# Barriers without a drain, a normalisation moved to ScalarE, and one matrix product folded into another, in a four-layer graph network

## The chip, the cores and the metric

The kernel runs on one core of a Trainium2 chip. The metric is the device time of one execution in microseconds. A core has five engines that run side by side and wait for each other through semaphores: TensorE (PE in the profile, its weight loads PEld), VectorE (DVE), ScalarE (ACT), GpSimd (POOL) and SyncE (SP), which here only issues DMAs. GpSimd issues the indirect DMAs: gathers and scatters of rows by an index.

## The reference

Four graph layers with a pre-normalisation over a graph of 50,000 nodes with 64 features and 25,000 edges sorted by destination. All in fp32; biases are inputs.

```python
def _layernorm(x): return (x - mean(x)) / sqrt(var(x) + 1e-5)

# layer 0: messages by a two-layer network, summed per destination, then an update network
h = maximum(_layernorm(x), 0)
m = relu(concat(h[src], h[dst], edge_attr) @ w_m1 + b_m1) @ w_m2 + b_m2
agg = segment_sum(m, dst)
x = x + h + relu(concat(h, agg) @ w_u1 + b_u1) @ w_u2 + b_u2
# layer 1: one of 32 matrices per edge type, mean per destination, and a self product
h = maximum(_layernorm(x), 0)
x = x + segment_sum(h[src] @ W[type], dst) / max(degree, 1) + h @ w_self + bias
# layer 2: attention by cosine similarity, softmax over the edges of one source
# layer 3: message h[src] @ W3.T + b3, mean per destination, relu, layernorm, gamma, beta
```

## The kernel before

The program is six blocks one behind another: `prepare`, `dense`, `layer0`, `layer1`, `layer2`, `layer3`. In each block every engine has its own list of instructions, written out by hand with semaphore waits; at the end of each `nc.Block()` all engines meet at a barrier (lines 339, 759, 1009, 1284, 1508 and 1789), where each drains its queue first.

`prepare` sorts if it must (here not), makes index columns, counts of edges per destination, flags that say whether an edge has the destination of the edge before it (`same`, broadcast to 128 partitions by one 6.3 MB load), and loads the weights. SyncE's last instructions there store two small arrays (lines 421 and 422) and wait for all that is under way.

`dense` computes layers 0 and 1 for all nodes as if they had no edges, 49 groups of 1024 nodes, and writes two tables. Meanwhile GpSimd gathers x for both ends of the edges of the first `EARLY` = 37 groups of edges, eight gathers a group.

The edge stages work on 49 groups of 512 edges (four tiles of 128). A group passes the engines in rounds: in round r an engine does a first part for group r, a second for group r - 1 and so on, so that several groups are under way. `rounds` writes the first and the last rounds out and runs the middle as a loop over pairs of rounds; `unrolled` writes all of them out. Buffers are mostly double (`g.buf`).

`layer0`, for group g: VectorE centres and scales the rows of both ends (`cen`); TensorE turns them (lines 1196 and 1198), ScalarE copies them to `ht` and `at`; TensorE multiplies by w_m1 (1222, 1223), ScalarE makes `hid` (relu with bias, 1161), TensorE multiplies by w_m2 (1236), ScalarE makes `msg` (1171); VectorE runs a scan over the 512 edges that adds up the messages of one destination (1065, `agg`); TensorE multiplies by the update matrix (1215, 1216), ScalarE makes `ut`, TensorE multiplies by w_u2; VectorE adds (`x1`, 1087), GpSimd scatters the rows of each destination's last edge (676), four scatters a group. A second normalisation and a self product for layer 1 follow. TensorE's order in a round is: turn g = r - 1, turn h1 of r - 4, update product of r - 2, message product of r - 1, self product of r - 4, w_m2 product of r - 1, w_u2 product of r - 2. GpSimd also gathers the groups that `dense` left over: three tiles in each of the first three rounds, then one tile (two gathers) a round until `LATE_TILES` = 48 tiles are in. SyncE loads attributes and clears a table.

`layer1`, for group g: GpSimd gathers the source rows of the table; VectorE sums them (1333), centres (1337), ScalarE squares (1393), VectorE sums the squares (1343), ScalarE takes the root (1397), VectorE inverts (1366) and scales with the relu (136, by `scale_rows`), ScalarE copies the result beside itself (1399), TensorE turns it (1440). ScalarE makes three shifted copies of the edge types (1389). VectorE makes four masks of 128x2048 (1322), each of which picks the edges of eight types; TensorE multiplies each by eight matrices in pairs (1417), adding up in PSUM; VectorE scans (1351), TensorE turns back (1429), VectorE scales by the degree and adds (1360, 1370), GpSimd scatters. A mask may overwrite its buffer when the products of the mask before last are done, and the first mask of a group waits for the turned rows:

```python
                    if n == 0:
                        vec.wait_ge(types_in[g.buf], (g.half + 1) * 16)
                        vec.wait_ge(types_shifted, (g.n + 1) * (WIDE - 1))
                        vec.wait_ge(turned, g.n + 1)
```

TensorE turns group r's rows between the products of masks 2 and 3 of group r - 1.

Of the kernel before, what the change touches and what calls it, by code (L numbers as in the profile page):

```python
# [12 lines left out]
P = 128  # L13
NODES = 50000
EDGES = 25000
D = 64
# [37 lines left out]
EARLY = 37  # L54
# [91 lines left out]
def build(nc, x, src, dst, attr, etype, w_m1, b_m1, w_m2, b_m2, w_u1, b_u1, w_u2, b_u2,  # L146
# [18 lines left out]
    k.more_row = nc.dram_tensor("more_row", [SLOTS], BF16)  # L165
    k.rel_rows = nc.dram_tensor("rel_rows", [RELS, D * D], F32)
# [6 lines left out]
    with ExitStack() as ctx:  # L173
# [11 lines left out]
        k.pe_wait, k.pool_wait, k.act_wait = sem("pe_wait"), sem("pool_wait"), sem("act_wait")  # L185
# [26 lines left out]
        k.wm2 = sb("wm2", [P, H])  # L212
        k.wu1x = sb("wu1x", [P, H])
        k.wu1a = sb("wu1a", [P, H])
# [5 lines left out]
        k.bm2 = sb("bm2", [P, 1])  # L220
# [18 lines left out]
def prepare(nc, k):  # L239

    with ExitStack() as ctx:
# [28 lines left out]
        scat = sb("scat", [ROWS, 2, P])  # L270
        falls = sb("falls", [ROWS, 2 * P])
# [45 lines left out]
        flipped = sem("flipped")  # L317
        rows_out = sem("rows_out")
# [14 lines left out]
        STEPS = SLOTS // COUNT_CHUNK * 2 + 7  # L333
        wide = k.slots[:, 0:SLOTS]
# [4 lines left out]
        with nc.Block() as block:  # L339
            @block.sync  # L340
            def _(sp):
# [26 lines left out]
                         (k.wm2[:, :], k.w_m2[:, :]), (k.wu1x[0:D, :], k.w_u1[0:D, :]),  # L368
                         (k.wu1x[D:P, :], k.w_u1[0:D, :]), (k.wu1a[:, :], k.w_u1[D:D + H, :]),
                         (k.wu2[:, :], k.w_u2[:, :]), (k.wself[0:D, 0:D], k.w_self[:, :]),  # L370
                         (k.wself[D:P, D:P], k.w_self[:, :]), (k.w3[:, :], k.w3_t[:, :]),
                         (k.bm1[:, :], k.b_m1.unsqueeze(1)), (k.bm2[:, :], k.b_m2.unsqueeze(1)),
# [50 lines left out]
                sp.wait_ge(rows_out, 64)  # L423
                sp.wait_ge(weights_in, 16 * len(loads))
# [30 lines left out]
            def _(pe):  # L455
# [32 lines left out]
                pe.wait_ge(rel_copied, 8)  # L488
                pe.wait_ge(idx_ready, 7)
# [21 lines left out]
            def _(vec):  # L511
# [126 lines left out]
                vec.tensor_copy(k.halves[D:P, :], k.ident[D:P, D:P]).then_inc(arrays_v, 1)  # L638
                vec.wait_ge(turned, 17)
# [81 lines left out]
def dense(nc, k):  # L721
# [5 lines left out]
    with ExitStack() as ctx:  # L727
# [31 lines left out]
        with nc.Block() as block:  # L759
# [198 lines left out]
def layer0(nc, k):  # L958
# [5 lines left out]
    with ExitStack() as ctx:  # L964
# [16 lines left out]
        hid = sb("l0_hid", [H, GS])  # L981
        msg = sb("l0_msg", [H, 2, GS])
# [12 lines left out]
        m1_done, hid_done, m2_done, msg_done = sem("l0_m1"), sem("l0_hid_done"), sem("l0_m2"), sem("l0_msg_done")  # L995
# [13 lines left out]
        with nc.Block() as block:  # L1009
            @block.sync  # L1010
            def _(sp):
# [8 lines left out]

                sp.wait_ge(zeroed, 1)
                rounds(sp, EG, 0, step)
# [21 lines left out]
            def _(vec):  # L1044
                vec.memset(zeros[:, :, :], 0.0).then_inc(zeroed, 1)

                def step(r):
# [11 lines left out]
                    if g.within(EG):  # L1059
                        vec.wait_ge(msg_done, g.n + 1)  # L1060
# [61 lines left out]
            def _(act):  # L1122
                def step(r):
# [33 lines left out]
                    if g.within(EG):  # L1157
                        act.wait_ge(m1_done, g.n + 1)
                        if g.from_first():
                            act.wait_ge(m2_done, g.n)  # L1160
# [6 lines left out]
                    if g.within(EG):  # L1167
                        act.wait_ge(m2_done, g.n + 1)
                        if g.from_second():
                            act.wait_ge(scanned, (g - 2).n + 1)  # L1170
# [835 lines left out]
```

## Time and profile before

| | us |
|---|---|
| median of 3 runs (lowest, highest) | 2894.01 (2891.28, 2904.08) |
| the profiled execution's own time | 2900.17 |
| its span, first to last instruction | 2898.5 |
| busy: PE, DVE, ACT, POOL | 1942.6, 2246.8, 892.4, 2009.8 |
| mean granted TensorE clock | 0.736 of full |

The stages run from 0 to 70 us (`prepare`), to 479 (`dense`), to 924 (`layer0`), to 1586 (`layer1`), to 2249 (`layer2`) and to 2898 (`layer3`). An engine that is busy for most of the span need not be the bound of every stage, so the rows below are cut by stage. Times are us unless marked ns; "idle before" is the time for which an engine had nothing to do ahead of a group's instructions, with what ended it. SPq, POOLq and the like are the sequencers, which wait, branch, drain and issue DMAs.

### The profile page before, as it was taken

Reading aid. Unit: us, or ns where it says so; the run is one execution under the profiler, and the core shown is the slowest. Engines: PE = TensorE matmul, PEld = TensorE weight load, DVE = VectorE, ACT = ScalarE, POOL = GpSimd, SP = SyncE. Lnnn points to the kernel's source line nnn. Section 1 sums busy time; section 2 is a strip of 40 time slices with the busy share of each in tenths; the row PEclk is TensorE's granted clock in tenths of the full one; section 3 lists DMA queues with packets and bytes.
Section 4 is the critical chain, followed back from the end, with each engine's and each line's share of the span. In section 5 each row is a group of like instructions: output and inputs, shape, how many; then the busy total and the mean of one; then the engine's idle time right before and its main releaser. Section 6 shows DMA issues by size and latency. Waiting matters only on the chain. (4 is left out here: it accounts for less than half of the span.)

```text
span 2898.5 us, 35201 instructions
## 1 busy us (share of the span) xinstructions
PE 1942.6 (67%) x8621; PEld 1177.3 (41%) x8621; DVE 2246.8 (78%) x4626; ACT 892.4 (31%) x1872; POOL 2009.8 (69%) x1778
## 2 busy tenths in 40 slices
PE   2788886999995777777774677777776344666200
PEld 1566654444442222222221577676675122333100
DVE  2899996888885999999996888888886799888300
ACT  0455453555553122121220333333333112222100
POOL 0777774777765566565554688888886777788787
PEclk9988887999997999999998555555555555555555
DMA  5344443222221111111110233433433664122222
GB/s 176 106 130 124 124 130 82 54 63 60 66 58 40 35 34 38 35 40 40 37 40 20 46 48 44 48 46 45 48 44 33 230 230 143 22 8 12 14 15 14
DMA packets 186554, 189.80 MB, mean 65 GB/s; under 512 B 115137, under 2 KB 125641, under 8 KB 186205
## 3 DMA queue, kind: packets, MB, share of 16 engines
q0 software_dynamic: 100352, 52.39, 15.2%
q1 hardware_dynamic: 86137, 136.78, 15.1%
q14 instruction: 53, 0.43, 0.0%
q8 instruction: 12, 0.20, 0.0%
HBM read 115.05 MB, written 83.20 MB: 68 GB/s over the span
## 5 line engine op out<-in xcount | busy, mean ns | idle before, releaser
L1417 PE MATMUL bank<-l_z,l_wrel 128*64 128x512 f32 x1568 | 395.2, 626 | 135.8 <-DVE l_z L1322 135.8
L1322 DVE SCALAR_TENSOR_TENSOR l_z<-l_types,relcol,bank 128x2048 f32<-128x2048 f32 x196 | 458.1, 2338 | 11.6 <-PE bank L1440 10.7
L1714 PE MATMUL bank<-l_v,l_equal 128*128 128x65 f32 x1568 | 346.0, 418 | 50.3 <-DVE l_equal L1580 26.6
L1552 POOL DMA_INDIRECT sum_table<-l_sums,l_add_ring x196 | 310.3, 1583 | 84.4 <-issue 58.2
L1714 PEld LDWEIGHTS bank<-l_v,l_equal 128*128 128x128 f32 x1568 | 338.2, 332 | 68.1 <-issue 68.1
L676 POOL DMA_INDIRECT out_dram<-slots,last_idx x196 | 306.3, 1563 | 66.4 <-issue 63.7
L676 POOL DMA_INDIRECT x_table<-slots,last_idx x196 | 194.8, 994 | 210.6 <-DVE slots L1370 161.9
L671 POOL DMA_INDIRECT slots<-in_x_dram,src_idx x196 | 206.8, 1055 | 156.2 <-issue 127.8
L676 POOL DMA_INDIRECT x_table<-l_x,last_idx x196 | 202.2, 1032 | 93.6 <-issue 55.2
L671 POOL DMA_INDIRECT slots<-sum_table,src_back x196 | 206.8, 1055 | 70.6 <-issue 53.9
L1417 PEld LDWEIGHTS bank<-l_z,l_wrel 128*64 128x64 f32 x1568 | 97.7, 139 | 358.5 <-DVE l_z L1322 234.0
L671 POOL DMA_INDIRECT slots<-x_table,src_back x196 | 200.4, 1023 | 59.6 <-issue 56.8
L1956 PE MATMUL bank<-flip,l_h 128*64 128x128 f32 x392 | 95.0, 424 | 213.7 <-DVE l_h L136 213.7
L671 POOL DMA_INDIRECT slots<-x_table,src_idx x196 | 189.1, 965 | 69.3 <-issue 58.2
L671 POOL DMA_INDIRECT slots<-in_x_dram,dst_idx x196 | 190.1, 970 | 63.5 <-issue 59.0
L1956 PEld LDWEIGHTS bank<-flip,l_h 128*64 128x64 f32 x392 | 76.8, 224 | 293.0 <-issue 293.0
L1735 PE MATMUL bank<-flip,l_h 128*64 128x128 f32 x392 | 95.0, 423 | 140.9 <-DVE l_h L136 140.9
L1389 ACT ACTIVATE l_types<-l_types 128x512 f32<-128x512 f32 x147 | 81.8, 619 | 269.7 <-DMA l_types<-type_row 269.7
L1735 PEld LDWEIGHTS bank<-flip,l_h 128*64 128x64 f32 x392 | 76.8, 223 | 148.6 <-issue 148.6
L1674 ACT ACTIVATE l_h_squares<-bank 128x256 f32<-128x256 f32 x49 | 18.8, 383 | 325.3 <-DVE l_prod L1618 325.3
L951 PEld LDWEIGHTS bank<-wu,ut 128*128 128x128 f32 x784 | 110.8, 218 | 1.4
L951 PE MATMUL bank<-wu,ut 128*128 128x64 f32 x784 | 108.5, 299 | 0.0
(273 smaller groups left out, 4356.6 us busy)
## 6 DMA issues: line engine op xcount, KB each, us to landing
x_table<-res SPq DMA_DIRECT2D x96, 256.0 KB
sum_table<-l_zeros SPq DMA_DIRECT2D x49, 292.5 KB
l_types<-type_row SPq DMA_DIRECT2D x49, 256.0 KB, 3.4
l_key_row<-src_row SPq DMA_DIRECT2D x49, 256.0 KB, 3.9
l_node_sums<-sum_table SPq DMA_DIRECT2D x16, 780.0 KB, 6.4
rows<-in_x_dram SPq DMA_DIRECT2D x48, 256.0 KB
l_outs<-x_table SPq DMA_DIRECT2D x16, 768.0 KB, 8.2
out_dram<-l_outs SPq DMA_DIRECT2D x16, 768.0 KB, 4.0
```

Source lines behind the costliest of these rows:

```text
L671: return pool.indirect_dma_start(to, None, table[:, :], bass.IndirectOffsetOnAxis(ap=index, axis=0))
L676: return pool.indirect_dma_start(table[:, :], bass.IndirectOffsetOnAxis(ap=index, axis=0), frm, None, bounds_check=NODES - 1, oob_is_err=F ...
L951: mm = pe.matmul(k.bank[6][0:NP, j * D:(j + 1) * D], ut[:, j % 2, at:at + NP], k.wu2[:, :], start=False, stop=True, skip_group_check=True)
L1322: vec.scalar_tensor_tensor(out=z[:, n % 2], in0=types[:, g.buf], scalar=k.relcol[:, n * WIDE:n * WIDE + 1], in1=k.bank[g.buf][:, :].unsque ...
L1389: act.activation(types[:, g.buf, n, :], types[:, g.buf, 0, :], ACT.Copy, bias=float(-2 * n)).then_inc(types_shifted, 1)
L1417: pe.matmul(k.bank[3 + g.buf][at:at + D, :], wrel[:, n, :], z[:, n // WIDE % 2, n % WIDE, :], start=n < 2, stop=n >= PAIRS - 2).then_inc(z ...
L1552: pool.indirect_dma_start(k.sum_table[:, :], bass.IndirectOffsetOnAxis(ap=add_ring[:, g.buf, t:t + 1], axis=0), sums[:, g.buf, t, :], None ...
L1674: act.activation(h_squares[:, 1], h_dst(g), ACT.Square).then_inc(h_sq_done, 1)
L1714: mm = pe.matmul(k.bank[5 * g.buf][:, t * (D + 1):(t + 1) * (D + 1)], equal[:, u, t * P:(t + 1) * P], v[:, u, :], start=u == 0, stop=u == ...
L1735: mm = pe.matmul(k.bank[1 + g.buf][0:D, at:at + P], h[:, g.buf, t, 1, :], k.flip[:, :], start=True, stop=True, skip_group_check=True)
L1956: mm = pe.matmul(k.bank[0][0:D, t * P:(t + 1) * P], h[:, g.buf, t, :], k.flip[:, :], start=True, stop=True, skip_group_check=True)
```

## The change

Three things. All six blocks get `no_gpsimd_drain=True`: at their barriers GpSimd's queue isn't drained. In layer 0 the second message product is linear and the scan only adds, so w_m2 is folded into the update matrix's lower part (`wmu` = w_m2 @ w_u1[64:]), the scan runs over `hid`, and the bias comes in as the number of edges so far (`counts`) times b_m2 @ w_u1[64:], both split into bf16 parts; `prepare` makes these, and SyncE loads the counts per group. In layer 1 ScalarE makes the sums, the centred squares with their sums, and the scaled rows with the relu, one tile at a time, from accumulating activations; VectorE is left with the reciprocal and the offset. ScalarE's list is written out instead of looped, as is SyncE's in layer 0. `EARLY` is 36 instead of 37, so `LATE_TILES` is 52.

```diff
-EARLY = 37
+EARLY = 36
@@ all six blocks
-        with nc.Block() as block:
+        with nc.Block(no_gpsimd_drain=True) as block:
@@ prepare, SyncE
-                sp.wait_ge(rows_out, 64)
-                sp.wait_ge(weights_in, 16 * len(loads))
+                sp.wait_ge(parted, 8)
+                sp.dma_start(k.per_edge[:, :].rearrange("a b -> (a b)").unsqueeze(0),
+                             edge_parts[:, :, :].rearrange("o a b -> o (a b)")).then_inc(rows_out, 16)
+                sp.wait_ge(parted, 10)
+                for n in range(2):
+                    sp.dma_start(k.count_rows[n, :].rearrange("(a q f) -> q a f", a=2, f=P), count_parts[:, n]).then_inc(rows_out, 16)
+                sp.wait_ge(rows_out, 7 * 16)
+                for n in range(2):
+                    sp.dma_start(k.per_edge_parts[3 * n:3 * n + 3, :], k.per_edge[:, :]).then_inc(rows_out, 16)
+                sp.wait_ge(rows_out, 9 * 16)
@@ prepare, TensorE (ahead of the key product)
+                pe.transpose(k.bank[0][:, 0:H], wm2[:, :], k.ident[:, :]).then_inc(folded, 1)
+                pe.matmul(k.bank[0][0:1, H:2 * H], bm2[:, :], wu1a[:, :], start=True, stop=True, skip_group_check=True).then_inc(folded, 1)
+                pe.wait_ge(parted, 2)
+                pe.matmul(k.bank[0][:, 2 * H:3 * H], wm2_t[:, :], wu1a[:, :], start=True, stop=True, skip_group_check=True).then_inc(folded, 1)
@@ prepare, VectorE (ahead of the copies that the last stores wait for)
+                vec.tensor_copy(wm2_t[:, :], k.bank[0][:, 0:H]).then_inc(parted, 1)
+                vec.tensor_copy(edge_left[:, :], k.bank[0][0:1, H:2 * H]).then_inc(parted, 1)
+                for n in range(3):
+                    vec.wait_ge(parted, 2 + 2 * n)
+                    vec.tensor_copy(edge_parts[:, n, :], edge_left[:, :]).then_inc(parted, 1)
+                    vec.wait_ge(parted, 3 + 2 * n)
+                    vec.tensor_tensor(edge_left[:, :], edge_left[:, :], edge_parts[:, n, :], ALU.subtract).then_inc(parted, 1)
+                vec.tensor_copy(count_parts[:, 0], count[:, :, :]).then_inc(parted, 1)
+                vec.wait_ge(parted, 9)
+                vec.tensor_tensor(count_parts[:, 1], count[:, :, :], count_parts[:, 0], ALU.subtract).then_inc(parted, 1)
+                vec.wait_ge(folded, 3)
+                vec.tensor_copy(k.wmu[:, :], k.bank[0][:, 2 * H:3 * H]).then_inc(parted, 1)
@@ layer 0, SyncE, for group r - 1 behind the loads of round r
+                def count_step(g):
+                    if g.from_second():
+                        sp.wait_ge(u1_done, (g - 2).n + 1)
+                    for n in range(2):
+                        sp.dma_start(counts[3 * n:3 * n + 3, g.buf, :], k.count_rows[n, bass.ds(g.n * GS, GS)].partition_broadcast(3)
+                                     ).then_inc(counts_in[g.buf], 16)
@@ layer 0: VectorE scans hid instead of msg; ScalarE has no msg; TensorE
-                        pe.matmul(k.bank[4][:, :], k.wu1a[:, :], agg[:, g.buf, :], start=True, stop=False)
+                        pe.wait_ge(counts_in[g.buf], (g.half + 1) * 32)
+                        pe.matmul(k.bank[4][:, :], k.per_edge_parts[:, :], counts[:, g.buf, :], start=True, stop=False)
+                        pe.matmul(k.bank[4][:, :], k.wmu[:, :], agg[:, g.buf, :], start=False, stop=False)
-                        pe.matmul(k.bank[3][:, :], k.wm2[:, :], hid[:, :], start=True, stop=True).then_inc(m2_done, 1)
@@ layer 1, VectorE: the lines 1333, 1337, 1343, 1366 and 136 give way to, behind mask 1,
+                        vec.wait_ge(rooted, g.n + 1)
+                        vec.reciprocal(inverse[:, g.buf, :], roots[:, g.buf, :]).then_inc(inverted, 1)
+                        vec.wait_ge(inverted, g.n * 2 + 1)
+                        vec.scalar_tensor_tensor(out=offset[:, g.buf, :], in0=shift[:, g.buf, :], scalar=0.125, in1=inverse[:, g.buf, :],
+                                                 op0=ALU.mult, op1=ALU.mult).then_inc(inverted, 1)
@@ layer 1, ScalarE, the whole list
+                def step(g):
+                    rows = xs(g)
+                    act.wait_ge(gathered[g.buf], (g.half + 1) * (TG * 16))
+                    for t in range(TG):
+                        if g.from_first() or t:
+                            act.wait_ge(summed, g.n * TG + t)
+                        act.activation(unused[:, 0, :], rows[:, t, :], ACT.Copy, accum_out=sums[:, g.buf, t:t + 1]).then_inc(summed, 1)
+                    if g.from_second():
+                        act.wait_ge(inverted, (g - 2).n * 2 + 2)
+                    act.wait_ge(summed, (g.n + 1) * TG)
+                    act.activation(shift[:, g.buf, :], sums[:, g.buf, :], ACT.Copy, scale=-0.125).then_inc(shifted, 1)
+                    act.wait_ge(shifted, g.n + 1)
+                    for t in range(TG):
+                        if g.from_first() or t:
+                            act.wait_ge(squared, g.n * TG + t)
+                        act.activation(unused[:, 1, :], rows[:, t, :], ACT.Square, scale=8.0, bias=shift[:, g.buf, t:t + 1],
+                                       accum_out=roots[:, g.buf, t:t + 1]).then_inc(squared, 1)
+                    act.wait_ge(squared, (g.n + 1) * TG)
+                    act.activation(roots[:, g.buf, :], roots[:, g.buf, :], ACT.Sqrt, scale=1.0 / (D * D),
+                                   bias=eps[:, 0:1]).then_inc(rooted, 1)
+                    act.wait_ge(types_in[g.buf], (g.half + 1) * 16)
+                    ...
+                    for n in range(1, WIDE):
+                        act.activation(types[:, g.buf, n, :], types[:, g.buf, 0, :], ACT.Copy,
+                                       bias=float(-2 * n)).then_inc(types_shifted, 1)
+                    act.wait_ge(inverted, g.n * 2 + 2)
+                    ...
+                    for t in range(TG):
+                        act.activation(h1[:, g.buf, t], rows[:, t, :].unsqueeze(1).to_broadcast([P, 2, D]), ACT.Relu,
+                                       scale=inverse[:, g.buf, t:t + 1], bias=offset[:, g.buf, t:t + 1]).then_inc(doubled, 1)
+                unrolled(EG, 0, step)
```

## Rows read from the trace of the kernel before

**Rows 1.** Busy time by stage: us, then busy us (instructions) of each engine, clock granted, DMA.

```profile
...
70.00:479.00 409.00, 319.56 (x1862) 240.11 (x1862) 355.76 (x638) 194.30 (x393) 286.15 (x296) 0.86 0.40 118
560.00:610.00 50.00, 47.69 (x203) 23.68 (x201) 40.85 (x95) 27.07 (x59) 38.28 (x36) 1.00 0.24 60
924.00:1586.00 662.00, 479.00 (x2156) 167.97 (x2156) 606.02 (x588) 131.96 (x294) 383.96 (x392) 0.95 0.15 37
...
```

**Rows 2.** The barriers' lines: engine, instruction, duration ns (min/median/max), start us.

```profile
...
L759 POOLq DRAIN  x1: 20372/20372/20372, 436.5 to 436.5; - x1
...
L759 SPq DRAIN  x1: 13/13/13, 478.3 to 478.3; - x1
...
L1009 POOLq DRAIN  x1: 7565/7565/7565, 916.2 to 916.2; - x1
...
L1284 POOLq DRAIN  x1: 6248/6248/6248, 1580.1 to 1580.1; - x1
...
L1508 POOLq DRAIN  x1: 4290/4290/4290, 2244.4 to 2244.4; - x1
...
L1789 POOLq DRAIN  x1: 4084/4084/4084, 2894.1 to 2894.1; - x1
...
```

**Rows 3.** SyncE's waits in preparation: us in total, times, longest us.

```profile
...
SPq L425 <- DMA same<-same_row: 5.2, 1, 5.2
...
SPq L339 <- DMA more_row<-more_rows: 0.5, 1, 0.5
...
```

**Rows 4.** Layer 0, one round in order of time: start us, us, engine, line.

```profile
...
706.38 1.28 DVE L1065 TENSOR_TENSOR_SCAN l_agg<-same,l_agg,l_msg 128x512 f32<-128x512 f32 x1 [0.55 <-ACT l_msg L1171]
...
711.93 0.28 PE L1179 MATMUL bank<-brel_parts,ones 65*128 65x256 bf16 x1
...
712.04 0.69 ACT L1161 ACTIVATE l_hid<-bank,bm 128x512 f32<-128x512 f32 x1 [0.87 <-PE bank L1223]
712.05 0.61 PE L1183 MATMUL bank<-wself,l_h1t 128*128 128x128 f32 x4
...
712.94 0.18 DVE L1115 RECIPROCAL l_inverse<-l_roots 128x4 f32<-128x4 f32 x1 [0.51 <-ACT l_roots L1165]
...
713.78 0.74 DVE L1057 TENSOR_REDUCE l_stats<-slots 128x4 f32 x2 [0.20 <-issue]
...
714.95 1.28 DVE L1065 TENSOR_TENSOR_SCAN l_agg<-same,l_agg,l_msg 128x512 f32<-128x512 f32 x1 [0.43 <-ACT l_msg L1171]
...
```

**Rows 5.** GpSimd in order of time: a scatter in layer 0, one in layer 2.

```profile
...
712.95 0.98 POOL L676 DMA_INDIRECT x_table<-l_x,last_idx  x1 [0.30 <-issue]
...
2235.40 1.55 POOL L1552 DMA_INDIRECT sum_table<-l_sums,l_add_ring  x1 [2.46 <-DMA sum_table<-l_sums,l_add_ring]
...
```

**Rows 6.** Layer 1, groups from 1000 to 1500: busy us, mean ns, idle before.

```profile
...
L1322 DVE SCALAR_TENSOR_TENSOR l_z<-l_types,relcol,bank 128x2048 f32<-128x2048 f32 x156 | 364.7, 2338 | 8.5 <-PE bank L1440 8.5
...
L1343 DVE TENSOR_REDUCE l_roots<-l_squares 128x4 f32<-128x256 f32 x39 | 16.3, 418 | 12.6 <-ACT l_squares L1393 12.4
...
L1389 ACT ACTIVATE l_types<-l_types 128x512 f32<-128x512 f32 x117 | 65.1, 619 | 209.6 <-DMA l_types<-type_row 209.6
L1399 ACT ACTIVATE l_h<-l_h 128x256 f32<-128x256 f32 x39 | 16.3, 417 | 163.6 <-DVE l_h L136 163.6
...
```

**Rows 7.** Layer 1, one round in order of time.

```profile
...
1209.55 2.34 DVE L1322 SCALAR_TENSOR_TENSOR l_z<-l_types,relcol,bank 128x2048 f32<-128x2048 f32 x1
...
1211.81 0.41 DVE L1343 TENSOR_REDUCE l_roots<-l_squares 128x4 f32<-128x256 f32 x1
...
1212.14 1.27 DVE L1351 TENSOR_TENSOR_SCAN l_agg<-same,l_agg,bank 128x512 f32<-128x512 f32 x1
...
1217.91 0.66 PE L1440 MATMUL bank<-ident,l_h 128*128 128x128 f32 x4
...
1221.81 2.34 DVE L1322 SCALAR_TENSOR_TENSOR l_z<-l_types,relcol,bank 128x2048 f32<-128x2048 f32 x1
```

**Rows 8.** DMA issues by line: count, KB each, median us to landing.

```profile
...
l_attr<-attr_s SPq DMA_DIRECT2D x49, 64.0 KB, 2.0
...
```

More of the change, by code:

```diff
@@ L757, in dense @@
         x2_out = k.pair_of_sems("x2_out", ctx)
-        with nc.Block() as block:
+        with nc.Block(no_gpsimd_drain=True) as block:
             @block.sync
@@ L980, in layer0 @@
         at = sb("l0_at", [ED, 2, GS])
-        hid = sb("l0_hid", [H, GS])
-        msg = sb("l0_msg", [H, 2, GS])
+        hid = sb("l0_hid", [H, 2, GS])
+        counts = sb("l0_counts", [6, 2, GS], BF16)
         agg = sb("l0_agg", [H, 2, GS])
@@ L1019, in step, with both @@
                                  zeros[:, :, :]).then_inc(cleared, 16)
+                def count_step(g):
[4 more added lines that the diff above has]
+                                     ).then_inc(counts_in[g.buf], 16)
+                def both(r):
+                    if r.within(EG):
+                        step(r)
+                    g = r - 1
+                    if g.within(EG):
+                        count_step(g)
                 sp.wait_ge(zeroed, 1)
-                rounds(sp, EG, 0, step)
+                unrolled(EG, 1, both)
                 sp.wait_ge(cleared, EG * 16)
@@ L1064, in step @@
                             vec.wait_ge(scanned, g.n)
-                        vec.tensor_tensor_scan(agg[:, g.buf, :], k.same[:, bass.ds(g.n * GS, GS)], msg[:, g.buf, :],
+                        vec.tensor_tensor_scan(agg[:, g.buf, :], k.same[:, bass.ds(g.n * GS, GS)], hid[:, g.buf, :],
                                                agg[:, (g - 1).buf, GS - 1:GS] if g.from_first() else 0.0,
@@ L1165, in step @@
                         act.activation(roots[:, 2 * TG:], roots[:, 2 * TG:], ACT.Sqrt, bias=k.eps_col[:, 0:1]).then_inc(rooted1, 1)
-                    g = r - 1
[L1167 to L1170, printed above, removed]
-                        act.activation(msg[:, g.buf, :], k.bank[3][:, :], ACT.Identity, bias=k.bm2[:, 0:1]).then_inc(msg_done, 1)
                 rounds(act, EG, 4, step)
@@ L1363, in step @@
                     mask(r - 1, 2)
-                    if now:
-                        vec.wait_ge(rooted, r.n + 1)
-                        vec.reciprocal(inverse[:, :], roots[:, :]).then_inc(inverted, 1)
                     if done:
```

112 lines of the change are left out of this document (48 added, 64 removed).

## The prediction

> **What bounds the kernel now.** I read three views: busy time by stage, the barriers, and one round of each changed stage in order of time. The stages run one behind another with a barrier between, so each has its own bound. In layer 0 TensorE is busy for 95% of a stretch with the clock granted in full. In layer 1 VectorE is busy for 92% of the whole stage, TensorE for 72% and ScalarE for 20% [rows 1]. At the barriers the reader is to see GpSimd's sequencer: it drains for 7.57, 6.25, 4.29 and 4.08 us behind layers 0 to 3. Behind the dense stage it drains for 20.37 us, over at 456.9, where SyncE reaches its own drain only at 478.3 [rows 2]. In preparation the last things landed are the load of "same" and, 0.5 us behind it, a small store [rows 3].
>
> A layer 0 round is a ring of engines: scan (706.38 to 707.66), four 512-column products until 711.93, hid at 712.04, the product with w_m2, msg, and the next scan at 714.95 [rows 4]: 8.57 us, and every engine is cheaper than that. GpSimd's part, a pair of late gathers and four scatters, is 38.28 us per 36 instructions plus 0.30 us of issue each, 8.2 us a round of six [rows 1, 5]. A layer 1 round is VectorE's own list: 39 rounds in 500 us, 12.8 us each [rows 6]. The undisturbed round from 1209.55 to 1221.81 takes 12.26, and VectorE's two waits of 12.4 and 8.5 us per 39 rounds (0.32 and 0.22 each) make up the rest [rows 6, 7].
>
> **The change, part by part.**
>
> *Barriers.* Without the drain, those behind layers 0 to 3 save 7.6 + 6.2 + 4.3 + 4.1 = 22.2 us; those behind preparation and the dense stage save nothing, since GpSimd is done long before SyncE there [rows 2]. Nothing else in the kernel hangs on the drain: each stage already waits for its scatters. Within layer 2 GpSimd waits 2.46 us for its scatters to land and then issues at once [rows 5], so the 4 to 8 us are the drain's own and no debt that the next gather must pay. Bounds: 0 to 22. I take 22.
>
> *Preparation.* VectorE gets 12 small operations ahead of the copies that the last stores wait for: six of the three-way split of the bias row, two on the counts (98x256), three copies out of PSUM. At the 0.18 to 0.42 us of VectorE's small operations [rows 4, 6], several of them in a chain with waits, that is about 3 us. SyncE then issues three more stores, waits for all seven, and issues two loads that must land too. The 3 us on VectorE are mostly covered: the large load holds SyncE for 5.2 us longer anyway [rows 3]. What isn't covered is the dependent pair of loads: 0.8 us of issue and 2.0 us to landing, as the small loads of attributes have [rows 8]. That is +3. Without the cover it would be +6; at the least the landing, +2. TensorE's two new products and one transposition (128 columns) stand in front of the key product, inside VectorE's 3 us.
>
> *Dense stage.* EARLY falls from 37 to 36: eight gathers move into layer 0. GpSimd idles at the end of the dense stage, so nothing is gained there; in layer 0 they fill four more rounds. Price 0 as long as a round is longer than GpSimd's 8.2 us; uncovered it is 8 x 1.25 = 10 us.
>
> *Layer 0.* Gone per round: the w_m2 product (1.07 us, a quarter of the 4.27 of the four before hid), msg (0.69 on ScalarE), and the scan's wait for them. Added: a bf16 product of 512 columns. One of 256 columns takes 0.28 alone and its follower starts 0.12 behind it [rows 4], so between 0.24 and 0.5 us; I take 0.24, as its followers are queued. What is late next? VectorE itself. Behind hid the second root must be taken, then reciprocal (712.94), scaling, and the two sums that open the next round (713.78 to 714.52) [rows 4]. So the scan moves from 714.95 only to 714.52: -0.43, +0.24, net -0.19 a round where removing the work alone would suggest -1.7. Over 45 rounds -9. In the fill one w_m2 product and one msg fall away ahead of the first scan: 1.8 us, or 2.8 if the clock is at half there, -3 as an estimate. The tail, one more trip: -2. Sum -14. Bounds: 0 (GpSimd fills the round, or the counts cost 0.5) and -27 (the alternating rounds each give 0.5). SyncE's queue gets two tiny DMAs a round that wait for the update product of two groups earlier; queued behind them are the attribute load and clearing, both issued rounds ahead. They are hidden by two rounds (16 us) against 2 us of landing.
>
> *Layer 1.* VectorE loses four operations per round (sum, centring, sum of squares, scaling). Each costs 0.33 net: the sum of squares starts at 1211.81, its follower at 1212.14 [rows 7]. That is -1.32. The wait for ScalarE's squares goes too: -0.32 [rows 6]. Added: a tiny product behind the reciprocal that must wait for it, and a scan that can't be issued early behind so short an instruction: 0.2 to 0.6, I take +0.4. Next in line is the transposed h1. TensorE's transpositions end at 1218.57, and VectorE will be ready for the next group's first mask at about 1218.57 too, since the last mask starts 0.32 earlier [rows 7]. A signal and a sequencer's start lie between: +0.25 (0 to 0.6). Net -0.99; over 48 rounds -47.
>
> ScalarE must then do per round: 8 accumulating operations 64 wide, 1 tiny one, the root, 3 shifts of types, 4 relus 128 wide. Its rows give 0.417 us for 256 columns and 0.62 for 512 [rows 6], so 0.27 for 64 and 0.32 for 128. Each pointer for scale or bias adds about 0.07 (hid at 0.69 [rows 4] against 0.62); reading out an accumulator and waiting for it about 0.2. So 4 x 0.47 + 4 x 0.54 + 0.6 + 3 x 0.56 + 4 x 0.45 = 8.1 us of an 11.8 us round. It needn't be quick: from one reciprocal to the next VectorE does four masks. The start of the stage has no cover. The first h1 now comes through 4 + 4 operations one behind another and the types' shifts, some 8 us for 3.4: +5. Layer 1 net -42. Bounds: -65 (no new wait, 1.6 a round less) and -10 (the transposition, one slot later in TensorE's order, eats 0.7 a round).
>
> A rule of the Trainium skill speaks against this: "ScalarE: Activation LUTs", Rules for kernel authors, puts relu, mul and add on VectorE and not on ScalarE. By it the move would lose time per element. In this trace the same 256 columns take 0.42 us on either engine in fp32 [rows 6, 7], and what decides is which one the round waits for.
>
> *Sum.* +3 - 22 - 14 - 42 = -75, on the profiled execution's 2900.2 us (2898.5 of span, 1.7 around it). That execution is 0.2% above the median of 2894.0. I set the sum on the median: 2819 us, -2.6%.
>
> **The rivals.**
>
> *A, the other side: ScalarE becomes the bound of layer 1, and the kernel slower.* Everything but the eight accumulating operations is 4.1 us a round. The other parts give back 33, so to be 15 us slower, layer 1 must lose 48, one microsecond a round: 13.8. Then each accumulating operation would have to cost (13.8 - 4.1) / 8 = 1.2 us, against 0.47 to 0.54 from rows. For it: four of eight in a strict chain, and no ScalarE accumulation stands in the trace. Against: a factor of 2.3. At 1.2 us each the time is 2909. Chance 0.04.
>
> *B, TensorE's clock in layer 0.* It is granted in full in layer 0 at 95% busy, and 0.86 in the dense stage at 78% [rows 1]. The change takes 0.8 us of 8.4 out of TensorE's round, so the share goes to about 0.87. If the clock fell as in the dense stage, 28% of the time at 1.2 GHz, where the ring's four products take 4.2 us more, rounds grow by 1.2 us: layer 0 +40 instead of -14, total 2873. Against: layer 1 at 72% has 0.95. The Trainium skill, "TensorE: Matmul & The Clock Gate", Part 1, has the throttled state as the default that activity lifts, which would allow this; the idle gap left in the ring is under 1 us. Chance 0.07.
>
> *C, the drain comes back.* GpSimd's work after its last DMA may have to be done in any case, in the next stage's first gather or behind the end of the program. Then 2841; if only the last one comes back, 2823. For it: the drains are of unlike length for like scatters, so they do wait for something. Against: [rows 5]. Chance 0.12.
>
> *D, layer 1's new wait.* The first mask waits for TensorE's transposition, which stands behind a mask's products, and more so when the clock drops. At 0.9 us a round instead of 0.25 the stage gives -11: 2850. Against: TensorE is 72% busy. Chance 0.12.
>
> *E, layer 0 gives nothing* because GpSimd's 8.2 us stretch with VectorE's activity: 2833. It lies within the range, chance 0.10.
>
> **How the numbers follow.** My case has 0.55: 2819, on its own 2795 to 2840. The best of all bounds, -22 - 27 - 60 + 2, gives 2787. C, D and E reach 2850. Leaving out A, B and the ends of the rest, 2 in 10, gives 2785 to 2850. Half a per cent is about what a measurement of this kernel can tell from no change (14 us, 2880). Only A and a mix of B and D reach there: faster 0.93, same 0.03, slower 0.04.
>
> **What would show it.** Right: no long POOL drain at four barriers and stages that begin 6 to 8, 6, 4 us sooner after the last scatter. Layer 0 rounds of about 8.3 us with the scan directly behind the two sums. Layer 1 rounds near 11.8, ScalarE 65 to 75% busy there, VectorE waiting only for the transposition. The dense stage begins at 73 instead of 70. Wrong: accumulating operations of a microsecond, a clock below 0.9 in layer 0, first gathers of several us, or VectorE waiting more than half a microsecond a round for TensorE in layer 1.

## The result, and the profile after

Before: 2896.43 us, the median of 20 runs (2890.39 to 2904.08). After: 2884.95 us, the median of 20 runs (2843.33 to 2941.09). The ratio is 0.9878 [0.9851, 0.9904], but like every ratio with an interval below it leaves out runs more than 1.5% above the kernel's fastest, here ten of twenty, which are this kernel's own behaviour, as the following shows; the medians of all runs stand at 0.996. The prediction was 2819 us, in 2785 to 2850: the kernel gained 12 us where 75 were forecast.

The spread is the first thing to read. The kernel before keeps within 0.5%, the changed one spans 3.4%, and its time follows the mean clock granted to TensorE in the run: 2843.33 us at 0.728, 2883.22 at 0.713 (the profiled one), 2941.09 at 0.694, with a correlation of -0.99 over the 20 runs and some 28 us for each 0.01.

The stages in the two profiled executions, each from the first instruction of one to the first of the next (us, before / after):

| stage | before | after | difference | predicted |
|---|---|---|---|---|
| preparation | 70.3 | 72.4 | +2.1 | +3 |
| dense | 408.4 | 398.8 | -9.6 | 0 |
| layer 0 | 445.3 | 507.8 | +62.5 | -14 and -7.6 |
| layer 1 | 662.5 | 600.1 | -62.4 | -42 and -6.2 |
| layer 2 | 662.4 | 657.1 | -5.3 | -4.3 |
| layer 3 | 649.6 | 645.3 | -4.3 | -4.1 |

Layer 1 gave more than forecast, and layer 0 took all of it. The busy time by stage, of the kernel after: us, then busy us (instructions) of PE, PEld, DVE, ACT and POOL, the granted clock, the DMA share and GB/s.

```profile
...
471.00:979.00 508.00, 465.79 (x1617) 233.04 (x1617) 336.58 (x785) 195.19 (x441) 315.93 (x300) 0.77 0.19 52
515.00:580.00 65.00, 58.23 (x244) 28.48 (x243) 51.34 (x121) 30.67 (x69) 48.94 (x49) 0.96 0.24 59
650.00:770.00 120.00, 120.00 (x301) 58.65 (x301) 61.89 (x144) 35.25 (x82) 52.02 (x52) 0.52 0.14 40
780.00:840.00 60.00, 52.75 (x222) 26.06 (x219) 47.26 (x113) 28.09 (x63) 45.57 (x44) 0.95 0.25 65
979.00:1579.00 600.00, 462.90 (x2156) 164.12 (x2156) 553.59 (x442) 333.36 (x1225) 384.05 (x392) 0.97 0.17 41
...
```

Against [rows 1], where layer 0 had 47.69 of 50 us busy at clock 1.00, it now has 0.77 over the stage. The clock's own record has, before, one unbroken stretch at 2.4 GHz from 496.0 for 413 us. After, it falls to 1.2 GHz at 574.3, 594.8, 833.7, 854.2, 874.7, 912.2 and 932.7 for 10.2 us each, and from 632.3 for 133 us (all times from the first instruction, as in the rows). In that long stretch TensorE is busy from end to end, as the row from 650 to 770 us shows with 120.00 of 120: it does the same products at half the rate.

One round at the full clock, of the kernel after, in order of time:

```profile
...
529.40 1.28 DVE L1118 TENSOR_TENSOR_SCAN l_agg<-same,l_agg,l_hid 128x512 f32<-128x512 bf16 x1
...
530.73 0.38 PE L1263 MATMUL bank<-l_counts,per_edge_parts 6*128 6x512 bf16 x1 [0.78 <-DVE l_agg L1118]
...
531.04 1.13 PE L1264 MATMUL bank<-l_agg,wmu 128*128 128x512 f32 x2
...
535.37 0.69 ACT L1214 ACTIVATE l_hid<-bank,bm 128x512 f32<-128x512 f32 x1 [0.93 <-PE bank L1272]
...
536.83 0.75 DVE L1110 TENSOR_REDUCE l_stats<-slots 128x4 f32 x2
...
537.49 1.27 DVE L1118 TENSOR_TENSOR_SCAN l_agg<-same,l_agg,l_hid 128x512 f32<-128x512 f32 x1
...
```

The scan stands directly behind the two sums, as forecast, and at the full clock the rounds are 8.25 and 8.37 us by turns, mean 8.31, where the undisturbed rounds of before are 8.48 and 8.57, mean 8.52. The same rows show something that the forecast put at nothing: TensorE is idle ahead of L1263, 0.78 us here, and 0.77 to 1.28 us in the rounds from 515 us to the first fall of the clock. In the kernel before, the wait at that place (L1215) is 0.13 to 0.42 us in the rounds from 515 to 580 us, as in these two:

```profile
...
699.32 1.12 PE L1215 MATMUL bank<-l_agg,wu1a 128*128 128x512 f32 x2 [0.42 <-DVE l_agg L1065]
...
707.72 1.13 PE L1215 MATMUL bank<-l_agg,wu1a 128*128 128x512 f32 x2 [0.16 <-DVE l_agg L1065]
...
```

And this is the kernel after with its clock at 1.2 GHz:

```profile
...
710.79 2.08 PE L1264 MATMUL bank<-l_agg,wmu 128*128 128x512 f32 x2
...
712.80 2.07 PE L1265 MATMUL bank<-l_ht,wu1x 64*128 64x512 f32 x2
...
716.81 2.07 PE L1272 MATMUL bank<-l_at,wm1e 32*128 32x512 f32 x2
...
718.91 0.69 ACT L1214 ACTIVATE l_hid<-bank,bm 128x512 f32<-128x512 f32 x1 [2.83 <-PE bank L1272]
...
```

The same products of 512 columns take 2.07 us in place of 1.12, and a round 13.4 to 14.0 us. ScalarE's `hid` (L1214) still takes 0.69.

Layer 1 after, groups from 1050 to 1550 us (busy us, mean ns, idle ahead), to be held against [rows 6]:

```profile
...
L1370 DVE SCALAR_TENSOR_TENSOR l_z<-l_types,relcol,bank 128x2048 f32<-128x2048 f32 x173 | 401.6, 2342 | 8.7 <-PE bank L1490 8.7
...
L1448 ACT ACTIVATE l_h<-slots,l_offset,l_inverse 128x128 f32<-128x128 f32 x172 | 70.8, 482 | 0.5 <-DVE l_offset L1384 0.4
L1433 ACT ACTIVATE l_unused<-slots,l_shift 128x64 f32<-128x64 f32 x169 | 58.8, 348 | 5.6
...
L1424 ACT ACTIVATE l_unused<-slots 128x64 f32<-128x64 f32 x168 | 42.4, 252 | 4.1
...
L1433 ACT ACTIVATION_READ_ACCUMULATOR l_unused<-slots,l_shift 128x1 f32 x170 | 31.7, 186 | 0.0
L1424 ACT ACTIVATION_READ_ACCUMULATOR l_unused<-slots 128x1 f32 x168 | 31.3, 187 | 0.0
...
```

VectorE's rounds are 11.59 and 11.67 us by turns, mean 11.63, where the mean of before is 12.88: 12.74 in the 31 rounds at the full clock, 13.42 in the 8 in which it falls. The accumulating operation is two instructions, 252 or 348 ns and a read of 187 ns; they overlap a little and one follows another every 0.38 us in the first pass and every 0.48 in the second. ScalarE's whole list takes 7.2 us of the round, from 1206.26 to 1213.44.

The barrier behind layer 0, at which [rows 2] has a drain of 7.57 us: kernel after, engine, instruction, duration in ns, start.

```profile
...
L1048 POOLq EVENT_SEMAPHORE  x2: 17/17/17, 978.8 to 978.9; - x2
...
```

And GpSimd's first gather of layer 1, kernel before, then kernel after:

```profile
...
924.76 1.00 POOL L671 DMA_INDIRECT slots<-x_table,src_idx  x1 [9.84 <-POOLq L1009]
...
979.71 1.00 POOL L710 DMA_INDIRECT slots<-x_table,src_idx  x1 [2.23 <-POOLq L1048]
...
```

GpSimd doesn't drain, and its idle time ahead of that gather is 7.61 us shorter, which is the drain; the gather itself takes as long as before.

### The profile page after: what moved, and what is told of

It reads as the page before. It is cut to its first block and busy times, and to the rows that moved or that the text cites. A ratio compares the mean times of both kernels' runs of the same rounds, so it can differ in the third digit from the quotient of the medians.

```text
span 2881.5 us, 35528 instructions
## 1 busy us (share of the span) xinstructions
PE 1972.9 (68%) x8577; PEld 1194.4 (41%) x8577; DVE 2194.7 (76%) x4491; ACT 1061.3 (37%) x2754; POOL 2003.6 (70%) x1778
## 5 line engine op out<-in xcount | busy, mean ns | idle before, releaser
L1467 PE MATMUL bank<-l_z,l_wrel 128*64 128x512 f32 x1568 | 381.2, 607 | 103.2 <-DVE l_z L1370 100.3
L1764 PE MATMUL bank<-l_v,l_equal 128*128 128x65 f32 x1568 | 346.0, 418 | 51.2 <-DVE l_equal L1630 27.3
L710 POOL DMA_INDIRECT slots<-in_x_dram,src_idx x196 | 196.0, 1000 | 160.0 <-issue 129.9
L710 POOL DMA_INDIRECT slots<-in_x_dram,dst_idx x196 | 196.6, 1003 | 63.2 <-issue 58.0
L990 PE MATMUL bank<-wu,ut 128*128 128x64 f32 x784 | 102.6, 289 | 0.0
```

The lines of the kernel that those rows point to most:

```text
L710: return pool.indirect_dma_start(to, None, table[:, :], bass.IndirectOffsetOnAxis(ap=index, axis=0))
L990: mm = pe.matmul(k.bank[6][0:NP, j * D:(j + 1) * D], ut[:, j % 2, at:at + NP], k.wu2[:, :], start=False, stop=True, skip_group_check=True)
L1467: pe.matmul(k.bank[3 + g.buf][at:at + D, :], wrel[:, n, :], z[:, n // WIDE % 2, n % WIDE, :], start=n < 2, stop=n >= PAIRS - 2).then_inc(z ...
L1764: mm = pe.matmul(k.bank[5 * g.buf][:, t * (D + 1):(t + 1) * (D + 1)], equal[:, u, t * P:(t + 1) * P], v[:, u, :], start=u == 0, stop=u == ...
```

## The experiments

Three theories were set against each other. First: the gap of 0.8 to 1.3 us that the fold leaves on TensorE lets its clock fall, and layer 0 pays. Second: the counts' transfers or SyncE's written-out queue disturb the ring, and the clock only follows. Third: the chip gives the program only so much full clock in all, and layer 1's gain took it from layer 0, as +62.5 and -62.4 suggest.

**1. The fold alone.** The kernel before with the diff's lines of preparation and layer 0 only; EARLY stays 37.

> The kernel before with the fold of layer 0 alone (its preparation, the counts' transfers and products, the scan on hid), 37 early groups, draining barriers and the old layer 1. Theory 1 (TensorE is left without work for 0.8 to 1.0 us of every round, its clock falls, and layer 0 pays): layer 0 lasts 480 to 520 us against 445.6 before, its granted clock has half-rate stretches, the time is 2896 + 2 + 60 = about 2955 us and its runs are spread over 1% or more. Theory 2 (the counts' transfers or SyncE's written-out queue disturb the ring, and the clock only follows): the same for this run. Theory 3 (the chip gives the program as a whole only so much full clock, and layer 1's faster rounds took layer 0's): layer 0 keeps its clock and lasts about 432 us, and the time is about 2885.

2940.29 us (2927.33 to 3014.85), 1.0149 [1.0123, 1.0175] against the kernel before. Layer 0 takes 484.3 us; the clock falls eleven times for 10.2 us from 648.7 on, with rounds of 10.0 to 10.7 us there. The third theory falls: layer 1 is the old one here, and layer 0 loses its clock all the same. The fold alone costs 43 us, 2940.29 against 2897.38.

**2. All but the fold.** The other way round: barriers and layer 1 of the diff only.

> The kernel before with the barriers without drain and the new layer 1, layer 0 and the preparation as before. Theories 1 and 2: layer 0 keeps its unbroken full clock and lasts 438 us, layer 1 about 600 us, the time is 2896 - 22 - 56 = about 2818 us (2805 to 2825) and spread by under 0.5%. Theory 3: layer 0 loses clock here too and lasts 480 us or more, the time is 2860 to 2890. The dense stage: 408 us if its 9.6 us came with the fold or with 36 early groups, 399 us if they came with the barriers.

2813.97 us (2811.07 to 2817.86), 0.9714 [0.9702, 0.9727]. Layer 0 takes 438.3 us with its clock unbroken for 413, layer 1 599.8.

```profile
...
468.00:906.00 438.00, 404.98 (x1666) 200.41 (x1666) 340.08 (x785) 227.34 (x490) 313.50 (x292) 0.97 0.22 59
515.00:580.00 65.00, 62.16 (x267) 31.63 (x267) 52.67 (x123) 35.84 (x77) 49.95 (x47) 1.00 0.23 56
...
```

The changed kernel without one of its three parts is 71 us faster than with it, and its layer 1 gains as much as with the fold.

**3. The product of the counts ahead of the wait.** It needs nothing of the scan, so it can run in the gap:

```diff
-                        pe.wait_ge(scanned, g.n + 1)
                         if g.from_first():
                             pe.wait_ge(ut_done, g.n)
                         pe.wait_ge(counts_in[g.buf], (g.half + 1) * 32)
                         pe.matmul(k.bank[4][:, :], k.per_edge_parts[:, :], ...)
+                        pe.wait_ge(scanned, g.n + 1)
                         pe.matmul(k.bank[4][:, :], k.wmu[:, :], agg[:, g.buf, :], ...)
```

> The changed kernel with the product of the counts put ahead of TensorE's wait for the scan, so that it runs in the gap (it needs nothing of the scan). Theory 1: the gap shrinks from 0.8-1.0 us to about 0.5-0.7 and the round by 0.3 us to 8.0; TensorE works the same 7.5 us in a shorter round, some 93% of it as in the kernel before; if that is enough for the clock, layer 0 lasts about 425 us and the time is about 2800; if it is not, the half-rate stretches stay and the time is 2850 to 2890. Theory 2: nothing changes in the clock, 2870 to 2885.

Median 2832.68 us, but from 2801.13 to 2926.51, again with the mean clock (0.735 at the fastest, 0.695 at the slowest). The ratio is 0.9689 [0.9668, 0.9710], by the medians of all runs 0.978. In the profiled execution (2805.88) the clock falls twice, for 10.2 and 27.3 us, and layer 0 takes 431.4 us. Rounds of 7.77 and 8.05 us at the start are indeed shorter. So the place of one 0.3 us product moves the median by 52 us, and the time still depends on how often the clock falls.

**4. Extra work in the gap.** The changed kernel, with a product that nobody reads:

```diff
+                        pe.matmul(k.bank[3][:, 0:448], k.wmu[:, :], ht[:, g.buf, 0:448],
+                                  start=True, stop=True, skip_group_check=True)
                         pe.wait_ge(scanned, g.n + 1)
```

> The changed kernel with one more product of 448 columns on TensorE in every round of layer 0, into a bank nobody reads, ahead of the wait for the scan: pure extra work in the gap. Theory 1: the clock stays full through layer 0, rounds of 8.3 to 8.45 us, layer 0 about 437 us against 508, and the time is about 2812 us with a small spread: extra work makes the kernel faster. Theory 2: the ring is disturbed as before, layer 0 stays near 508 us or gets longer, the time is 2885 or more.

2801.15 us (2799.05 to 2807.02), 0.9670 [0.9658, 0.9683]. The stage, and two stretches of it:

```profile
...
473.00:897.00 424.00, 401.56 (x1715) 199.54 (x1715) 334.69 (x785) 197.21 (x441) 323.45 (x300) 0.97 0.23 62
515.00:580.00 65.00, 63.51 (x279) 31.91 (x278) 53.59 (x127) 31.36 (x71) 50.43 (x48) 1.00 0.22 60
510.00:860.00 350.00, 340.07 (x1481) 170.01 (x1479) 286.90 (x675) 169.17 (x380) 272.85 (x254) 1.00 0.23 64
...
```

Layer 0 takes 424.0 us in place of 507.8, with the counts' transfers, the written-out queue and every wait as they were; the clock is full from 488.5 for 403 us and the rounds are 8.25 and 8.37, as in the kernel after at the full clock. The second theory falls, and the first is shown for this stage: 49 products more make the kernel 84 us faster. Against the run without the fold on the same chip (2813.97) the fold is now worth -12.8 us.

**5. Both, with 192 columns.** The product of the counts ahead of the wait, and an extra product of 192 columns behind it.

> As the kernel with the product of the counts ahead of the wait for the scan, and in what is left of the gap an extra product of 192 columns that nobody reads. Theory 1 (the gap on TensorE costs the clock): the clock stays full in layer 0, rounds of 7.8 to 8.05 us, layer 0 about 408 us, the time is about 2801 - 16 = 2785 us with a spread under 0.5%. Against it: GpSimd's scatters, which VectorE waited for in parts of the last run with rounds of 7.9, hold the round at 8.2 or more; then layer 0 is 418 to 430 us and the time 2795 to 2805.

2805.17 us (2796.47 to 2807.82), 0.9679 [0.9661, 0.9697]: the clock is full from 511.5 on, yet layer 0 takes 431.1 us, 7.1 more than in run 4. The fill, the stage's first rounds, accounts for more than that: its clock is at 1.2 GHz until 511.5, in run 4 until 488.5, and the first three rounds take 35.0 us in place of 24.7. Why the stage isn't shorter than run 4's, with a ring that does 7.77 us rounds at its start, the waits from 600 to 850 us (us in total, times, longest) and a stretch of 100 us say:

```profile
...
DVE l_x L1140 <- DMA x_table<-l_x,last_idx: 39.9, 29, 1.9
...
600.00:700.00 100.00, 94.87 (x421) 48.62 (x422) 79.64 (x190) 51.11 (x109) 78.54 (x71) 1.00 0.22 63
...
```

The rounds go 7.9, 8.9, 7.9, 8.6, mean 8.38 from 612 us on. VectorE can't write x1 before the scatters out of the same buffer have landed, and GpSimd has no time to spare: 78.54 us in 71 instructions, with 0.30 us of issue each, fill the 100 us. The expectation's "against it" named this, though the stage and the time lie 1 and 0.2 us above its ranges.

**6. The dense stage too.** As run 5, and in the dense stage an extra product ahead of `pe.wait_ge(ut_done, g.n * 2 + 2)`:

```diff
+                        pe.matmul(k.bank[1][:, 0:384], k.wu1x[0:D, :], h0t[0:D, 0:384], start=True, stop=True, ...)
```

> The same, and in the dense stage one extra product of 384 columns a round in TensorE's gap of 1.5 us ahead of the update's second product. If the half-rate stretches of the dense stage (58 to 102 us of its 350 in the profiles so far) come from that gap, the clock stays full there, the stage goes from about 400 to 375 to 390 us and the time to about 2770. If the dense stage is bound elsewhere (the gathers on GpSimd), the clock rises and the stage stays at 395 to 400. If the gap was not it, neither changes, or the stage gets longer by up to 46 x 0.2 = 9 us.

2791.02 us (2788.02 to 2795.49), 0.9634 [0.9619, 0.9649]. That is 14.2 us below run 5. The dense stage takes 393.0 us, where runs 4 and 5 have 401.1 and 398.3; so its gap was worth filling. The expected 375 to 390 and 2770 weren't reached. Layer 0 takes 423.7, with first three rounds of 24.1 us; so of the difference to run 5's profile 5 us are the dense stage's, and 7 layer 0's, which the faster fill more than covers.

**7. The barriers alone.**

> The kernel before with the barriers without drain alone. By the drains in the rows of before the time falls by 22 us (7.6 + 6.2 + 4.3 + 4.1), each behind its own stage. If the dense stage's 9.6 us came with the barriers, it lasts 399 us here too and the time falls by 32; if it is chance of the one profiled execution, the stage can last anything from 398 to 408 and the median falls by 22.

2875.61 us (2869.12 to 2877.06), 22.0 less than the kernel before beside it (2897.58), 0.9922 [0.9906, 0.9937]. The time outside the span is 1.8 us, as before (1.7), so nothing comes back behind the end. In the profiled execution the dense stage takes 403.9 (408.4 before), layer 0 438.0 (445.3), layer 1 659.7 (662.5), layer 2 658.7 (662.4) and layer 3 645.8 (649.5). Layer 1 gives 2.8 where its drain was 6.2, with 76 us at 1.2 GHz in place of 69; whether these belong together stays open.

**8. The extra product at 64 columns.** Run 4 with 64 in place of 448.

> The changed kernel with the extra product in layer 0's gap at 64 columns in place of 448: the same instructions, waits and order, a seventh of the work. Theory 1: too little work to hold the clock, the half-rate stretches stay, layer 0 near 500 us, the time 2860 to 2890 and spread over 1%. If it was not the work but the place of one more instruction that helped, the time is 2801 as with 448 columns.

2834.09 us (2831.91 to 2841.59), 0.9790 [0.9772, 0.9808]. Layer 0 takes 458.9 us and behind the fill the clock falls three times for 10.2 us and twice for 23.9.

```profile
...
471.00:929.00 458.00, 414.63 (x1715) 221.48 (x1715) 335.24 (x785) 196.38 (x441) 316.71 (x300) 0.88 0.22 57
570.00:635.00 65.00, 58.29 (x278) 31.92 (x278) 53.21 (x126) 31.37 (x71) 49.45 (x48) 1.00 0.24 63
...
```

The same instructions as in run 4, a seventh of the columns, 33 us more: it is the work that holds the clock, and not the place of one more instruction. But both expectations missed in size. Sixty-four columns already bought 51 of the 84 us that 448 gain over the changed kernel, and without its spread; why the runs agree so well here was not found.

**9. Layer 1 alone.**

> The kernel before with the new layer 1 alone. Nothing that runs before layer 1 differs from the kernel before, so the dense stage shows what chance does: if its length goes with its half-rate stretches (so far 0.2 to 0.25 us of stage for each us of them), it lies between 397 and 408 us on that line; if it is 408 again, the shorter stage of the other runs came with an edit. Layer 1 about 600 + 6 us of drain, the time 2897 - 60 = 2837 us and the clock full all through layer 1.

2838.53 us (2834.52 to 2839.11), 55.1 less than the kernel before beside it (2893.61), 0.9806 [0.9783, 0.9829]. Nothing ahead of layer 1 is changed, and still the dense stage takes 401.1 us and not 408.4: chance of the profiled execution. So the 398.4 of run 2, by which its expectation would give the difference to the barriers, doesn't show that either. Layer 1 takes 605.7 us with its drain, 56.8 less than before.

**10. A narrower second message product, unfolded.** Run 2 with the product of w_m2 over 64 columns from the second group on. The kernel leaves out the other 448 columns of messages, so it no longer computes the model:

```diff
-                        pe.matmul(k.bank[3][:, :], k.wm2[:, :], hid[:, :], ...)
+                        width = 64 if g.from_first() else 512
+                        pe.matmul(k.bank[3][:, 0:width], k.wm2[:, :], hid[:, 0:width], ...)
```

> The kernel before with the barriers and the new layer 1, and the second message product of layer 0 done over 64 of its 512 columns from the second round on (the rest of the messages is left out, so the numbers of this kernel are not those of the model). No fold, no counts, SyncE's queue as before: only TensorE has less to do. Theory 1: the ring is 0.9 us shorter, but VectorE's or GpSimd's order then holds the round near 8.0 to 8.4 us and TensorE has a gap, its clock gets half-rate stretches, and taking work away makes layer 0 no shorter than 438 us or longer, with a spread over 1%. Theory 2 (the counts' transfers or the written-out queue disturbed the ring): the clock stays full, layer 0 lasts about 400 us and the time is 2775.

2804.48 us (2800.47 to 2811.27), 0.9692 [0.9664, 0.9719]; layer 0 takes 427.7. The kernel has nothing of the fold and lies 9.5 us below run 2 (5.7, with each held against the kernel before on its own chip). Neither theory's number came: the clock falls only for 3.4 us at a time, six times, and waits for scatters (21.3 us in 9 rounds from 600 to 850) hold the round, 7.8 to 9.6 us, mean 8.49 from 607 us on. It confirms run 5 on the ring's floor. For the first theory it is a miss: TensorE is busy for 90.31 of the 100 us from 600, less than the 97.03 of run 4, and yet the clock is 0.97 there. Why its falls stay short was not found.

**11. Extra products of 448 and 512 columns.** Run 4, and in the dense stage 512 columns in place of run 6's 384.

> The changed kernel with extra products in both gaps: 448 columns a round in layer 0 ahead of the wait for the scan, 512 columns a round in the dense stage (384 gave 8 us less than none: 393 us). The clock full in layer 0 (424 us) and, if the dense stage's clock goes on rising with the work, a dense stage of 385 to 392 us; the time 2785 to 2795 us. If the product now fills the gap and stands in the way of the update, the dense stage is back at 400.

2790.40 us (2789.09 to 2790.71), 0.9639 [0.9616, 0.9661]: the narrowest spread of all. It is level with run 6 (103 us below the kernel before beside it, where run 6 is 107 below), and both beat the two kernels of this study.

```profile
...
72.00:458.00 386.00, 326.03 (x1960) 224.28 (x1960) 353.24 (x638) 192.34 (x393) 282.42 (x288) 0.98 0.40 124
458.00:882.00 424.00, 402.06 (x1715) 199.79 (x1715) 334.63 (x785) 197.25 (x441) 322.46 (x300) 0.97 0.22 62
...
```

The dense stage takes 386.3 us at clock 0.98, where the row of before has 0.86.

## Why the prediction was wrong

*Layer 0, -14: this step failed.* The sum has no term for TensorE's clock: it takes the stage to stay at the full clock, as it was before. In fact the clock is 0.77 over the stage, which takes 62.5 us more, although the drain's 7 us are gone. The step's mechanics held: the scan directly behind the sums, a round of 8.31 against 8.52 (-0.21, forecast -0.19), and with the clock kept a stage of 424.0 against 438.3 in run 2, which is -14.3. Rival B named the mechanism and got 0.07, on two readings. One was "the idle gap left in the ring is under 1 us": it is 0.77 to 1.28 us, and that is enough, as run 4 shows by filling it. The other was that layer 1 at 72% busy has 0.95: this took one stage as evidence for another, and the share of busy time doesn't carry over. The kernel after has TensorE busy in layer 1 for less of the time than in layer 0, with an idle gap of 1.1 us in each round, and its clock stays full for 567 us:

```profile
...
1050.00:1550.00 500.00, 404.77 (x1896) 143.20 (x1894) 485.79 (x388) 289.75 (x1061) 325.94 (x332) 1.00 0.17 41
...
```

What makes the two stages unlike stays open. The prediction did list a clock below 0.9 in layer 0 as a sign of being wrong, and that sign came.

Rival B's price was too low as well, by two terms. It took 28% of the time at 1.2 GHz from the dense stage; here 238 of 508 us are. And it let only the ring's four products slow down, 4.2 us; a round at half the clock took 13.7, 5.4 more, as then everything on TensorE stands in the ring. That B's 2873 is only 12 us short of the median is partly luck, as layer 1 and the dense stage gave back more than it assumed. The range ended below both.

*The range and the chances.* With the best runs at 2843 and the worst at 2941, this kernel has no single time. Faster by over 0.5%, given 0.93, is what 8 of the 20 runs show against the median of before; 3 are slower by over 0.5%, and the median is within 0.5%. A rival that turns a stage from a steady clock to an unsteady one needed a range open above, not a point. At the other end, the best of all bounds uses -60 for layer 1, where the part's own bound is -65; with that it is 2782.

*Barriers, -22: right.* Run 7 measures -22.0, between -18 and -27 by its interval. C, by which all or the last of it comes back, is refuted by the rows: no time came back in the first gather of layer 1 or behind the end, and in the changed kernel layers 2 and 3 give 5.3 and 4.3 us where their drains were 4.3 and 4.1.

*Layer 1, -42: mis-sized.* Run 9 measures -55. The round lost 1.25 us, not 0.99, from 12.88 (500 us over 39 had given 12.8). The wait for the transposition was put at +0.25. It is 0.20 in each of 43 rounds (8.7 us), as forecast; but the 8.5 us of such waits in the rows of before, read as 0.22 in each of 39 rounds, are 8 waits of 1.06 us, in the 8 rounds in which the clock fell, and they are gone. So on balance this term is nothing. The scan's lateness, put at +0.4, is 0.34 (0.43 us from the reciprocal at 1207.48 to the scan at 1207.91, where the next operation stood 0.09 behind it before). With the four operations at -1.32 and the wait for the squares at -0.32, as forecast, that adds up to -1.30. The start, put at +5, is +3.7: the first mask starts 16.0 us behind the release in place of 12.3. The clock, 0.97 from 1000 to 1500 before, is full throughout there after. By the rounds of before, 13.42 us with a fall and 12.74 without, that is an estimated 0.14 us a round of the 1.25, some 7 us of the stage. Run 9, with layer 1 alone changed, has the clock full there too, so it comes with this part of the change; through what is open. ScalarE was put at 8.1 us a round and needs 7.2; its accumulating operations, put at 0.47 and 0.54, take 0.38 and 0.48. The 0.2 for reading out an accumulator had no row behind it; it measured 0.19. A and D are refuted by the same rows. Of the Trainium skill's rule in "ScalarE: Activation LUTs", Rules for kernel authors, the trace says what was forecast: ScalarE pays 0.41 us for each of four scalings (1.65 in all, from 1207.88), and no one waits for them.

*Preparation, +3:* +2.1. VectorE's small operations there are 11, not 12; what the 2.1 are made of stays open.

*Dense stage, 0:* -9.6 in the profiled pair, but run 9 has it at 401.1 with nothing changed ahead of it. The stage follows its stretches at 1.2 GHz: from 110 us to its end they sum to 116 us in the kernel before (stage 408.4), 97 in run 7 (403.9), 87 in run 9 (401.1), 84 in run 4 (401.1), 81 after (398.8), 45 in run 6 (393.0) and 14 in run 11 (386.3). It was taken for a stage that only the change could move; its 0.86 was the first sign, in the rows already, that a stage of this kernel can lose its clock.

The Trainium skill, "TensorE: Matmul & The Clock Gate", Part 1, has throttled as the default and activity as what releases it. The traces agree in part: the clock is 0.97 over layer 0 in runs 2 and 4 and 0.77 after, by what stands in the gap. But in the kernel after it stayed at 1.2 GHz for 133 us in which TensorE was busy without a break.

## What to carry to other kernels

When an edit takes work off TensorE in a stage that holds the full clock, ask first whether TensorE then waits longer once a round. If it does, give a real chance to the case that the clock falls, price it at half the clock with everything on TensorE in the ring, and leave the range open above. The share of busy time doesn't settle it: layer 1 kept the full clock at 81% busy, and run 10 nearly did at 90%, where layer 0 lost it at 90%. So try it. The cheap test, and here the cure, is a product that nobody reads, put in TensorE's order ahead of the wait: 448 columns a round turned layer 0 from 69 us longer than in run 2 into 14 us shorter, and 512 columns more made the dense stage 15 us shorter. A wide spread of runs is a sign of it, though run 8 had five falls behind the fill without it. Before shortening a ring further, look at which engine's own list is next: here GpSimd's gathers and scatters at 8.4 us a round.

## What the runs showed of the hardware

- In the kernel after the clock stayed at 1.2 GHz for 133 us while TensorE was busy throughout, and came back by itself; falls of 10.2 us (layer 0) and of 3.4 us (dense stage) occur in the same execution.
- The kernel after held the full clock for 567 us of layer 1 with TensorE busy for 404.77 of 500 us, and first lost it in layer 0 in a stretch in which TensorE was busy for 58.23 of 65.
- The same kernel, run 20 times, had mean clocks from 0.694 to 0.728 and times 98 us apart, where the kernel before keeps within 14 us.
- GpSimd's drain behind layers 0 to 3 costs its 4 to 8 us and nothing later pays for it: -22.0 us with all six left out, of which the first two had cost nothing.
- An accumulating operation of ScalarE over 64 columns is an ACTIVATE of 0.25 us (0.35 with a pointer for the bias) and a read of 0.19 us, and repeats every 0.38 to 0.48 us.
